# Two attentions and two row phases as one stage of 48 sets, with two unit banks and three score banks while row work runs

**Trace summary.** The page is one execution under the profiler, slowest core; times in us unless marked ns, Lnnn a source line. Parts: engine busy times, 40 slices in busy tenths (PEclk is TensorE's granted clock), DMA queues, the critical chain, the costliest instruction groups (busy, mean ns, idle before and its releaser), DMA issues. The chain is left out here.

```text
span 1286.4 us, 20612 instructions
## 1 busy us (share of the span) xinstructions
PE 997.1 (78%) x6918; PEld 668.3 (52%) x6918; DVE 803.0 (62%) x1740; ACT 628.9 (49%) x1218; POOL 391.5 (30%) x566
## 2 busy tenths in 40 slices
PE   0968999999716998499999996356199999998920
PEld 0863444444214578434444431245199888988920
DVE  2658888887024788398888850367326565665636
ACT  2320677777712444117777775233136665666611
POOL 2341222112203454302112221156311444544423
PEclk9985999999956799759999999677599999999965
DMA  5136122100062102551320001341145777777453
GB/s 190 46 94 108 37 44 56 29 14 10 12 208 64 34 13 62 113 91 22 59 47 10 12 10 27 107 88 32 58 148 185 251 226 230 255 244 251 158 211 133
DMA packets 82183, 128.34 MB, mean 100 GB/s; under 512 B 21483, under 2 KB 54251, under 8 KB 77108
## 3 DMA queue, kind: packets, MB, share of 16 engines
q1 hardware_dynamic: 72756, 105.22, 29.4%
q0 software_dynamic: 9344, 22.07, 5.3%
HBM read 101.52 MB, written 30.57 MB: 103 GB/s over the span
## 5 line engine op out<-in xcount | busy, mean ns | idle before, releaser
L1075 DVE TENSOR_REDUCE b_mraw<-b_psU 128x1 f32<-128x512 f32 (+3 forms) x768 | 368.0, 548 | 83.3 <-PE b_psU L1101 50.3
L1057 ACT ACTIVATE b_pt<-b_psE 128x512 f32<-128x512 f32 (+1 forms) x640 | 307.8, 566 | 127.5 <-PE b_psE L1114 124.6
L1098 PE MATMUL b_psU<-b_k,b_q 96*128 96x512 bf16 (+3 forms) x768 | 250.3, 358 | 45.2 <-DMA b_k<-k_parts_scratch 32.0
L1114 PE MATMUL b_psE<-b_q,b_k 99*128 99x512 bf16 (+3 forms) x768 | 220.2, 329 | 8.8 <-ACT b_pt L1057 3.4
L1004 POOL TENSOR_SCALAR_AFFINE_SELECT b_pt<-b_pt 128x512 f32<-128x512 f32 (+1 forms) x96 | 76.0, 792 | 353.9 <-DVE b_nm L1079 177.4
L1134 PE MATMUL b_psO<-b_pt,v 128*32 128x512 f32 (+3 forms) x1536 | 145.2, 495 | 1.4 <-POOL b_pt L1004 0.9
L1098 PEld LDWEIGHTS b_psU<-b_k,b_q 96*128 96x128 bf16 x768 | 76.6, 101 | 125.8 <-DVE b_mraw L1075 72.0
L1114 PEld LDWEIGHTS b_psE<-b_q,b_k 99*128 99x128 bf16 x768 | 70.2, 98 | 108.2 <-ACT b_pt L1057 61.6
L1549 PE MATMUL m_psG<-m_x_hi,m_gu_hi 128*128 128x256 f32 x416 | 120.6, 290 | 0.0
L1549 PE MATMUL m_psG<-m_x_hi,m_gu_lo 128*128 128x256 f32 x416 | 118.4, 285 | 0.0
L1549 PE MATMUL m_psG<-m_x_lo,m_gu_hi 128*128 128x256 f32 x416 | 118.3, 284 | 0.0
(11 more groups left out here) (261 smaller groups left out, 1873.9 us busy)
## 6 DMA issues: line engine op xcount, KB each, us to landing
m_raw_gu<-in_gu SPq DMA_DIRECT2D x27, 1024.0 KB, 4.9
m_raw_dn<-in_dn SPq DMA_DIRECT2D x27, 512.0 KB, 4.4
b_q<-q_parts_scratch SPq DMA_DIRECT2D x16, 384.0 KB, 7.3
b_q<-q_parts_scratch SPq DMA_DIRECT2D x16, 256.0 KB, 7.9
ctx_scratch<-b_ob SPq DMA_DIRECT2D x128, 32.0 KB
c_inv<-rden_scratch SPq DMA_DIRECT2D x64, 64.0 KB
c_ctx_raw<-ctx_scratch SPq DMA_DIRECT2D x16, 256.0 KB, 3.6
q_parts_scratch<-a_piece SPq DMA_DIRECT2D x24, 128.0 KB
```

The lines of the kernel that those rows point to most:

```text
L1057: nc.scalar.activation(pt[x % P_BUFS][:, j, 0:width], psE[(REP * x + j) % E_BUFS][:, 0:width], ACT.Exp, scale=scale).then_inc(s_p, 1)
L1075: nc.vector.tensor_reduce(at, psU[u % U_BUFS][:, 0:nk], AX.X, ALU.max).then_inc(s_max, 1)
L1098: last = nc.tensor.matmul(out[:, 0:nk], q[0:STACK, g * REP + j, qb * P:(qb + 1) * P], k[0:STACK, g, k0:k0 + nk], start=True, stop=not diag ...
L1114: last = nc.tensor.matmul(psE[x % E_BUFS][:, col:col + w], k[rows, g, kb * P:(kb + 1) * P], q[rows, g * REP + j, q0:q0 + w], start=True, s ...
```

**Starting point.**

| what | value |
|---|---|
| time, median of 3 runs | 1299.68 us (1296.47 to 1302.01) |
| the profiled execution's own time | 1288.83 us |
| its span in the trace | 1286.4 us |
| TensorE (PE) matmuls busy | 997.1 us, 78% |
| VectorE (DVE) busy | 803.0 us, 62% |
| ScalarE (ACT) busy | 628.9 us, 49% |
| GpSimd (POOL) busy | 391.5 us, 30% |
| granted TensorE clock, mean | 0.876 of full speed |

**Computes.**

```python
x = x + layernorm(attn0(layernorm(x)))       # row-wise norms; attn0: q, k, v, softmax, output projection
x = x + layernorm(ffn0(layernorm(x)))        # softmax over 64 experts, 8 kept: flat * w_sum + w_dense @ expert_bias
x = x + layernorm(attn1(layernorm(x)))
x = x + layernorm(ffn1(layernorm(x)))        # 16 experts of 256, 4 kept per token, and one shared expert

# an attention, per head:
scores = einsum('bqhd,bkhd->bhqk', q, k) * scale
probs = softmax(where(causal, scores, -inf))
ctx = einsum('bhqk,bkhd->bqhd', probs, v)
```

**Change tried.** One stage of 48 sets takes the place of both attentions and of the second and third row phase. A set is one group of four heads for one range of query blocks (0 to 3, 4 and 5, or 6 and 7); the order is all 8 groups of the first range, then of the second and the third, for layer 0, and the same for layer 1. The row work of a range is put into slots between the scores of later sets, in the same in-order queue of each engine. The heads' queries and keys are loaded anew for each set into four buffers. The two PSUM banks of the row work belong to units and scores as a third and a fourth bank until the row work begins (set 9); from there units have two banks and scores three. Probabilities have four buffers in place of six. Queries lie in quarters of 256 tokens, so that scores and values come in pieces of at most 256 columns. The division by the softmax sum goes from VectorE to GpSimd, as does the subtraction that splits the row phases' weights. The expert stage transposes and splits the rows of the shared expert itself, which the last row phase did before. The first row phase keeps its plan.

```diff
-        plan = Plan(4, hops)
+QUERIES = [(0, 4), (4, 6), (6, 8)]
+KINDS = len(QUERIES)
+PACKS = [[[(0, 0, 512, 0)], [(3, 384, 128, 0), (1, 128, 384, 128)], [(2, 256, 256, 0)]],
+         [[(kb, 0, 256, 0), (kb + 1, 0, 256, 256)] for kb in (0, 2)] + [[(5, 128, 128, 0), (4, 0, 256, 128)]],
+         [[(kb, 0, 256, 0), (kb + 1, 0, 256, 256)] for kb in (0, 2, 4)] + [[(7, 128, 128, 0), (6, 0, 256, 128)]]]
+SETS = KINDS * LAYERS * NKV
...
+SLOTS = 4
-P_BUFS = 6
-U_BUFS = 4
-E_BUFS = 3
+P_BUFS, U_BUFS, E_BUFS = 4, 2, 3
+VALUES_AT = ((3, 7, 11), (3, 6, 10), (3, 6, 10, 14))
...
+def ring(total, early, extra, banks):
+    bank = [n % (banks + extra) if n < early else (n - early) % banks for n in range(total)]
+    seen, since = {}, []
+    for n, at in enumerate(bank):
+        since.append(seen.get(at))
+        seen[at] = n
+    return bank, since
+
+EARLY_U, EARLY_E = UNIT0[10], E_AT["score", SCORE0[9]]
+U_BANK, U_SINCE = ring(UNIT0[-1], EARLY_U, 1, U_BUFS)
+E_BANK, E_SINCE = ring(len(IN_E), EARLY_E, 1, E_BUFS)
...
+SECTIONS = [Plan((0, 9, 46, 55), FIRST_HOPS, range(0, 4)), Plan((0, 9), FIRST_HOPS, range(4, 6)),
+            Plan((0, 9), FIRST_HOPS, range(6, 8)), Plan((0, 7, 14, 21), LATER_HOPS, range(0, 4)),
+            Plan((0, 7), LATER_HOPS, range(4, 6)), Plan((0, 7), LATER_HOPS, range(6, 8))]
+SPAN = [(SCORE0[9] + 12, SCORE0[20] + 8), (SCORE0[20] + 10, SCORE0[27]), (SCORE0[27] + 2, SCORE0[35] + 8),
+        (SCORE0[35] + 10, SCORE0[41] + 8), (SCORE0[41] + 12, SCORE0[48] - 2)]
...
+def slot_places():
+    places = [[] for _ in range(SCORE0[-1])]
+    for n, (start, end) in enumerate(SPAN):
+        free = [p for p in range(start, end) if p - SCORE0[set_of(p)] not in VALUES_AT[kind_of(set_of(p))]]
+        for slot in range(SECTIONS[n].slots):
+            places[free[slot * len(free) // SECTIONS[n].slots]].append((n, slot))
+    return places
...
+        psU = [b.ps(f"psU{n}", [P, 512]) for n in range(U_BUFS)]
+        psE = [b.ps(f"psE{n}", [P, 512]) for n in range(E_BUFS)]
+        psO = b.ps("psO", [P, 512])
+        psA, psB = (b.ps(f"psR{n}", [P, 512]) for n in range(2))
+        psU.append(psA)
+        psE.append(psB)
+        regions = {"A": psA[:], "B": psB[:]}
...
+            def divide(X):
+                pool.wait_ge(s_inv, 16 * REP * (X + 1))
+                at = slice(0, queries(X))
+                nc.gpsimd.tensor_tensor(ob[X % 2][:, at], ob[X % 2][:, at], inv[:, at], ALU.mult).then_inc(s_on, 1)
...
+            def unit(u):
...
+                if U_SINCE[u] is not None:
+                    pe.wait_ge(s_max, U_SINCE[u] + 1)
...
+                    while q0 < q1:
+                        to = min(q1, (q0 // QUART + 1) * QUART)
+                        q_at = q0 // QUART * REP * QUART + j * QUART + q0 % QUART
+                        last = nc.tensor.matmul(psE[E_BANK[E_AT["score", k]]][:, col:col + to - q0], stack[rows, slot, k_at:k_at + P],
+                                                stack[rows, slot, q_at:q_at + to - q0], start=True, stop=True)
+                        col, q0 = col + to - q0, to
...
+            for X in range(SETS):
+                c = kind_of(X)
+                for s in range(SCORE0[X + 1] - SCORE0[X]):
+                    p = SCORE0[X] + s
+                    score(X, s)
+                    half = len(PLACES[p + 1]) // 2
+                    ahead(PLACES[p + 1][:half])
+                    if s in VALUES_AT[c] and not (s == VALUES_AT[c][0] and X == 0):
+                        values(valued)
+                        valued += 1
+                    ahead(PLACES[p + 1][half:])
+                    for n, slot in SLOTS_AFTER[p - LATER["PE"]]:
+                        SECTIONS[n].step(slot, parts[n // KINDS])
+            values(valued)
+            for slot in range(SECTIONS[LAST].slots):
+                SECTIONS[LAST].step(slot, parts[1])
...
-            row_phase(nc, "a0_", const, attn, io, before=0)
-            attention_phase(nc, "b0_", 0, const, attn, io)
-            row_phase(nc, "c0_", const, attn, io, after=0, ffn=True, before=1)
-            attention_phase(nc, "b1_", 1, const, attn, io)
-        row_phase(nc, "c1_", const, None, io, after=1, moe=moe)
+            first_phase(nc, "a_", const, v_of, io)
+            core_phase(nc, const, v_of, io, moe)
         moe_phase(nc, "m_", const, moe, io, out)
```

More of the change, by code:

```diff
@@ L34 @@
 CHUNKS = 7
+LAYERS = 2
 WCOLS = CHUNKS * P
@@ L76, in apart @@
     engine.nop(nofuse=True)
-def one(ap_of_blocks, i):
-    return ap_of_blocks[:, bass.ds(i, 1), :].rearrange("p a w -> p (a w)")
 class Plan:
[L90 to L109, removed]
@@ new lines, in step, with order, adds, rstd_of @@
+    def step(self, slot, parts, oldest_first=True):
+        for hop, i in list(self.at(slot)) if oldest_first else list(self.at(slot))[::-1]:
+            if hop in parts:
+                parts[hop](i)
+    def order(self):
+        return [pair for slot in range(self.slots) for pair in self.at(slot)]
+def adds(m):
+    return 5 * (m // 3) + 2 * (m % 3)
+def rstd_of(pool, nc, n, i, neg_half):
+    pool.wait_ge(n["s_mv"], i + 1)
+    nc.gpsimd.tensor_scalar(n["rstd"][:, i, :], n["mv"][:, i, 1:2], EPS, 1.0, ALU.add, ALU.mult).then_inc(n["s_ve"], 1)
+    pool.wait_ge(n["s_ve"], i + 1)
+    nc.gpsimd.tensor_tensor(n["rstd"][:, i, :], n["rstd"][:, i, :], neg_half[:], ALU.pow).then_inc(n["s_rstd"], 1)
+    pool.wait_ge(n["s_rstd"], i + 1)
+    nc.gpsimd.tensor_scalar(n["shift"][:, i, :], n["mv"][:, i, 0:1], n["rstd"][:, i, :], -1.0, ALU.mult,
+                            ALU.mult).then_inc(n["s_shift"], 1)
@@ L143, in row_phase @@
[L143 to L164, removed]
@@ L179, in row_phase @@
[L179 to L195, removed]
@@ L234, in row_phase @@
-        sums = []
-        plan.run({h: (lambda i, h=h: sums.append((h, i))) for h in ("d_add", "g_add")})
-        n_first = KC if after is not None else 0
-        split_slot = [-1] * n_first + [(3 + 4 * k if after is not None else k) for k in range(len(splits) - n_first)]
-        assert before is None or max(split_slot) + 1 < plan.slot("p_q0a", 1)
-        def sums_after(stage, i):
-            return sums.index((stage, i)) + 1
+        norm = norm_of(b, "a")
+        s_load = sem("s_load")
@@ L473, in _ @@
+            for slot in range(plan.slots):
+                if slot < KC:
+                    split(slot)
+                plan.step(slot, parts)
         @block.gpsimd
         def _(pool):
[L475 to L485 removed]
@@ new lines, in rope @@
+                for n, dst in enumerate((t_cos[m % 2], t_sin[m % 2])):
+                    if u == 2:
+                        nc.vector.scalar_tensor_tensor(out=dst[:, 0, :], in0=out[:, n, :], scalar=bqk[:, 4 + n:5 + n],
+                                                       in1=table[:, 2 + n, :], op0=ALU.add,
+                                                       op1=ALU.mult).then_inc(s_rope, 1)
+                        continue
+                    for half in range(2):
+                        nc.vector.scalar_tensor_tensor(out=dst[:, half, :], in0=out[:, half, :],
+                                                       scalar=bqk[:, 2 * u + half:2 * u + half + 1], in1=table[:, n, :],
+                                                       op0=ALU.add, op1=ALU.mult).then_inc(s_rope, 1)
@@ new lines, in _, with a_turn, parts_of, values_of @@
+            dve.wait_ge(s_load, 16 * len(loads))
+            for slot in range(plan.slots):
+                if 1 <= slot <= KC:
+                    split(slot - 1)
+                plan.step(slot, parts)
+        @block.tensor
+        def _(pe):
+            def a_turn(i):
+                pe.wait_ge(norm["s_out"], i + 1)
+                if i >= 1:
+                    pe.wait_ge(s_n_lo, i)
+                for k in range(KC):
+                    last = nc.tensor.transpose(psT[:, k, :], yt[:, k * P:(k + 1) * P], ident[:])
+                last.then_inc(s_nTp, 1)
+            def parts_of(i, u, half):
+                if i % 2 == 0:
+                    return
+                quarter = i // 2
+                m = 3 * quarter + u
+                if half == 0:
+                    if m == 0:
+                        pe.wait_ge(s_w_lo, KC)
+                    if u == 0:
+                        pe.wait_ge(s_n_lo, i + 1)
+                    if m >= 2:
+                        pe.wait_ge(s_rope, ropes(m - 1))
+                at = slice((2 * u + half) * P, (2 * u + half + 1) * P)
+                hi, lo = n_hi[quarter % 2], n_lo[quarter % 2]
+                for k in range(KC):
+                    for j, (wt, a) in enumerate(((wq_hi, hi), (wq_hi, lo), (wq_lo, hi))):
+                        last = nc.tensor.matmul(psQ[m % 2][:, half, :], wt[:, k, at], a[:, k, :],
+                                                start=(k == 0 and j == 0), stop=(k == KC - 1 and j == 2))
+                if half == 1:
+                    last.then_inc(s_qk, 1)
+            def values_of(i, half):
+                if i % 2 == 0:
```

(208 more changed lines are left out.)

1453 lines of the change are left out of this document (767 added, 686 removed).

**Outcome.** Change in run time: +5.4%.

The kernel became slower: 1368.37 us (median of 4 runs, 1363.98 to 1374.02) against 1298.08 us (1296.37 to 1302.01), a ratio of 1.0539 with a 95% interval of 1.0488 to 1.059. The profiled execution has a span of 1362.2 us against 1286.4, 75.8 us more.

What follows compares the result with a forecast made beforehand. Attention was taken as bound by TensorE: 600 us of work at 88% busy gives 682, plus 25 before and 40 behind, 747 against 808 us. With 8 us given back in the expert stage, likeliest 1245 us, range 1175 to 1310.

Steps and rivals of the forecast that it cites:

- 600 us of TensorE work: Middle part: TensorE's 655 busy us, about 582 at full clock, plus 20 for pieces of 256 columns.
- the 88%: Middle part: TensorE busy 88% of the time, so 600 us of its work becomes 682 us.
- the two unit banks: Between VectorE and TensorE during row work: each row operation ahead of a maximum can hold TensorE; within the 88% busy.
- the 20 us for pieces: Attention: 512 more score matmuls and as many more value pieces, estimated at 20 us more TensorE work.
- 510 of its 541 us: VectorE in the replaced middle part: it keeps some 510 us of its 541 us busy time.
- The rival named as the strongest: In-order engines hold one another at nearly every row step; TensorE busy about 75%, kernel about 1365 us; slower overall: 0.19.
- The 40 us for the row chain behind the last set: End of the middle part: the last two blocks' row chain, which nothing hides, adds about 40 us.
- the expert stage, forecast 8 us longer: Expert stage: gives back about 8 us, as the shared tiles are transposed and split there.

**Why the prediction was wrong.**

The forecast was 1245 us, faster by 4%; measured were 1368 us, slower by 5.4%. It reckoned with 600 us of TensorE work at full clock (582 us read from the kernel before, and 20 us more for products cut into pieces of 256 columns), let that work fill 88% of its time, 682 us, and added 25 us ahead of it and 40 behind: 747 us for the whole middle part in place of 808. The middle part took 883 (92 to 975 us).

**The step that failed** is the 88%. The amount of work was about right: from the first to the last output TensorE was busy 667.3 us at a mean granted clock of 0.91, which is some 607 us at full clock. But they took 788.2 us, so the share in the forecast's own terms was 77%: TensorE was busy 85% of the time, and the clock took the rest. The forecast laid the missing 12% on the two unit banks, on row operations ahead of maxima and on row work ahead of masks. Beyond the 20 us for pieces it put at nothing what the attention loses in its new form with no row work at all.

**The main cause.** The attention itself got slower by 136 us, with no row work in it, and putting the row work between its sets saved only 52 us. With the row work taken out of the sets, the 47 sets from the first output to the last took 577.8 us; at the pace of the kernel before (28.2 us for three sets' work, TensorE busy 27.28) they are 442. The row work and the refill around it took 211 us between the two attentions and 104.5 behind the second before, 316 together; now it takes 210 us among the sets and 53.8 behind them, 264. With 9 us less ahead of the first output and 1 us more in the expert stage, +136 - 52 - 9 + 1 is the 76 us of the two spans.

**What the 136 us are made of**, by taking parts out one after another: one bank less for units and for scores, 22 us (577.8 to 555.5 with three unit and four score banks throughout); the division by the softmax sum in GpSimd's queue, with its transfers, 51 us (555.5 to 504.2 without it; 41 us of the whole kernel when it alone was left out with the row work in place); the rest, 62 us, is left over 442. Of this rest, by an estimate from the busy times, TensorE was idle some 34 us longer than at the old pace and busy some 29 us longer. For the idle part the trace shows TensorE waiting for masks (23.4 us) and for the copy of the outputs (17.1 us): by the code, values follow one pack behind the scores where two packs lay between before, the last mask of a set mostly stands behind the splitting of the next set's maxima in GpSimd's queue, and outputs are copied 48 times where they were 32 times. That part was read from the trace and the code and not tried alone; for the 29 busy us the cause stays open. The times of these stretches are those of one execution each.

**The division was given no wait.** In the kernel before it stood in the row phases, on VectorE (16 operations, 10.8 us), and not in the attention. The forecast had VectorE keep 510 of its 541 us and gave the division, which the change takes to GpSimd, no time there. In GpSimd's queue it waits for sums that go out to memory and come back, 213.5 us of GpSimd's time in 42 waits, and the causal masks, on which the next values hang, stand behind it. Without the division the sets of blocks 0 to 3, with no row work, went from about 12 us to 9.2. Whether it would have cost less on VectorE was not tried.

**Pieces were mis-sized, to the other side.** The forecast saw that single products overlap (276 ns for 256 columns, 382 for 512) and still estimated 20 us more for the pieces. With the pieces alone put into the kernel before, a steady group kept its 28.20 us and the kernel its time (ratio 1.0001, 0.998 to 1.0022).

**The clock was taken as given.** The forecast scaled TensorE's work to full clock and then added idle time, as though idle time left the clock alone. The mean granted clock was 0.99 to 1.00 in the attentions before, 0.97 in the sets without row work, 0.91 with it. Its two levels can be seen a few microseconds apart, in a pair of score pieces of the same shape just before and some time after TensorE had waited 0.49 us for a maximum and run small products of the row work, 64 columns wide; the granted clock was 1.00 around the first pair and 0.50 around the second:

```profile
273.48 0.38 PE L1366 MATMUL b_psE<-b_stack 99*128 99x256 bf16 x2
...
276.86 0.63 PE L1366 MATMUL b_psE<-b_stack 99*128 99x256 bf16 x2
```

```profile
273.00:274.00 1.00, 0.73 (x6) 0.23 (x4) 0.93 (x4) 0.59 (x2) 0.44 (x3) 1.00 0.00 0
276.80:277.60 0.80, 0.80 (x5) 0.51 (x4) 0.42 (x1) 0.80 (x2) 0.00 (x0) 0.50 0.17 54
```

The cost can be read where the division was taken out of the sets without row work: the same 4720 products then took 456.1 us of TensorE's time in place of 475.2, at a mean clock of 0.99 in place of 0.95, while its idle time fell from 80 to 48 us. So waits were paid twice, 32 us as idle time and 19 as slower work. The Trainium skill says in "TensorE: Matmul & The Clock Gate", Part 1, that the gate lets TensorE run at full or at half rate by how busy it has been of late. The trace agrees, with 0.38 against 0.63 us for the pair. Of the 210 us that row work adds, 167 are more TensorE busy time (667.3 against 500.3), the row work's own products among them, and 43 idle; how much of the 167 is the clock was not measured apart. By the mean clocks, as an estimate, the clock took 60 us of the busy time with row work and 15 without, 45 us more.

**What the forecast had right.** The rival named as the strongest, in-order engines that hold one another at row steps so that TensorE's share is 75%, gave 800 us for TensorE's work and 1365 us for the kernel; 788 and 1368 came, at 77%. Its size was right, and its cause in part only: reckoned the same way, the 47 sets without any row work stood at 84% (485 of 577.8 us), so about half of the 181 us beyond TensorE's work, 93, needs no row step. That it came so close is partly luck. The unit banks, which the forecast named, trade against the score banks: with three unit and two score banks while row work ran, the kernel took 1356.14 us, 1.1% less. The 40 us for the row chain behind the last set were 54; the expert stage, forecast 8 us longer, took 1 us more.

**What to carry to other kernels.**

Work moved into the gaps of another stage pays only if the stage keeps its own pace in its new form; time that form first, without the work that is to be hidden, since here it lost 136 us while the hiding won 52. An operation that waits for a round trip through memory doesn't belong in an in-order queue ahead of operations that feed the bounding engine, however short it is itself: 48 divisions of about 1 us each cost, with their transfers, 41 us of the kernel. TensorE's times read at a granted clock of 1.00 hold only where the clock stays there, so a forecast that adds idle time has to ask what the clock will be.

**What the runs showed of the hardware.**

Matmuls of half the width cost nothing extra here: in the kernel before, a steady group with its products cut into pieces, 298 matmuls, took the same 27.28 us of TensorE's time in 28.20 us as with 227. A piece of 256 columns shows 274 ns as a single instruction and one of 512 columns 382, but the times of single matmuls overlap and can't be added: in the cut kernel's first attention 510 pieces of 274 ns, 140 us as a sum, covered 104.3 us.
